# Attention's pair loop written out, and another order of sums and waits in the feed-forward

### What does this kernel compute?

```python
h = concat(cls_tok, cls_token, conv16x16(x) + conv_b) + pos_emb        # 64 x 198 x 192
n = layernorm(h)
q, k, v = n @ Wq.T + bq, n @ Wk.T + bk, n @ Wv.T + bv                 # 12 heads of 16
q, k = rope(q), rope(k)
h = h + softmax(causal(q @ k.T / 4)) @ v @ Wo.T + bo
n = layernorm(h)
patch = gelu(n[:, 6:] @ W1 + b1) @ W2 + b2                            # 192 -> 768 -> 192
cls[i] = gated sum over a few experts of gelu(n[:, i] @ A1[a] + b) @ A2[c] + b
out = h + concat(cls, patch)
```

### What was edited?

In attention the loop of eight iterations is replaced by the same steps written out, on every engine that walks the pairs. In the feed-forward the first tile's down product waits for the low part of each chunk just ahead of that chunk's products, in place of one wait for all six; and VectorE's additions, which stood together at the start of the next pair's step, are split by tile: those of tiles 0 and 1 stand among the copies of the same step, those of tile 2 after the normalisation of the next.

```diff
 def over_pairs(engine, steps, begin=-4):
-    for r in range(begin, 3):
-        steps((0, r))
-    with engine.Fori(0, 8) as g:
-        for r in range(3, 6):
-            steps((g, r))
-    for r in range(27, 34):
+    for r in range(begin, B // 2 + 2):
         steps((0, r))
...
             def down(g, r, t):
                 p = g * 4 + r
-                if t == 0:
-                    pe.wait_ge(s_lo, p * FC + FC)
                 after(pe, s_result, p * TP - TP + t + 1)
                 rows = slice(t * 128, t * 128 + 128)
                 for c in range(FC):
+                    if t == 0:
+                        pe.wait_ge(s_lo, p * FC + c + 1)
...
-            def finish(g, r):
+            def finish(g, r, t):
...
-                for t in range(TP):
-                    dve.wait_ge(s_down, p * TP + t + 1)
...
+                dve.wait_ge(s_down, p * TP + t + 1)
...
             def steps(g, r):
-                if pair_live(*later(g, r, -1)):
-                    finish(*later(g, r, -1))
                 if pair_live(*later(g, r, 2)):
                     normalise(*later(g, r, 2))
+                if pair_live(*later(g, r, -1)):
+                    finish(*later(g, r, -1), 2)
                 if pair_live(*later(g, r, 1)):
-                    for c in range(4):
+                    for c in range(3):
                         high(*later(g, r, 1), c)
+                if pair_live(g, r):
+                    finish(g, r, 0)
+                if pair_live(*later(g, r, 1)):
+                    high(*later(g, r, 1), 3)
                 if pair_live(*later(g, r, 2)):
                     z_low(*later(g, r, 2))
                 if pair_live(*later(g, r, 1)):
                     for c in range(4, FC):
                         high(*later(g, r, 1), c)
+                if pair_live(g, r):
+                    finish(g, r, 1)
                 if pair_live(*later(g, r, 3)):
                     moments(*later(g, r, 3))
```

More of the change, by code:

```diff
@@ L1175, in high @@
                 dve.tensor_copy(hidden_hi[:, r % 2, c, :], hidden[:, c % UB, :]).then_inc(s_hi, 1)
-            def finish(g, r):
+            def finish(g, r, t):
                 p = g * 4 + r
                 y = result[:, r % 2]
-                for t in range(TP):
-                    dve.wait_ge(s_down, p * TP + t + 1)
[L1183 to L1189, removed]
+                dve.wait_ge(s_down, p * TP + t + 1)
+                if t == 0:
+                    after(dve, s_stored[r % 2], (g * 2 + r // 2) * 64)
+                dve.tensor_tensor(y[:, t, :], ps_down[t][:, 0:D], b2[:, :], ALU.add).then_inc(s_sum, 1)
+                dve.wait_ge(s_sum, p * 2 * TP + 2 * t + 1)
+                dve.tensor_tensor(y[:, t, :], y[:, t, :], h[:, r, t, :], ALU.add).then_inc(s_sum, 1)
+                dve.wait_ge(s_sum, p * 2 * TP + 2 * t + 2)
+                dve.tensor_tensor(y[:, t, :], y[:, t, :], ps_down[t][:, D:2 * D], ALU.add).then_inc(s_result, 1)
             def steps(g, r):
-                if pair_live(*later(g, r, -1)):
-                    finish(*later(g, r, -1))
                 if pair_live(*later(g, r, 2)):
                     normalise(*later(g, r, 2))
+                if pair_live(*later(g, r, -1)):
+                    finish(*later(g, r, -1), 2)
                 if pair_live(*later(g, r, 1)):
-                    for c in range(4):
+                    for c in range(3):
                         high(*later(g, r, 1), c)
+                if pair_live(g, r):
+                    finish(g, r, 0)
+                if pair_live(*later(g, r, 1)):
+                    high(*later(g, r, 1), 3)
                 if pair_live(*later(g, r, 2)):
```

### What did one profiled run look like?

The page is one execution under the profiler, slowest core; times in us unless marked ns, Lnnn a source line. Parts: engine busy times, 40 slices in busy tenths (PEclk is TensorE's granted clock), DMA queues, the critical chain, the costliest instruction groups (busy, mean ns, idle before and its releaser), DMA issues. The chain is left out here.

```text
span 1604.3 us, 44631 instructions
## 1 busy us (share of the span) xinstructions
PE 1503.3 (94%) x13094; PEld 1239.9 (77%) x13094; DVE 1163.2 (73%) x6064; ACT 660.1 (41%) x1465; POOL 830.4 (52%) x1950
## 2 busy tenths in 40 slices
PE   5789999999999999999999999999689999999978
PEld 4667777777777777777777777777589999999967
DVE  3578877877768877688676888765268888888851
ACT  1234454444544445444454444533333333333321
POOL 4345655555545555455464556543255656666530
PEclk9799999999989999899898999999989999999989
DMA  5566455655556545575545765452251112111100
GB/s 183 113 122 135 102 112 120 127 123 97 119 110 126 127 97 115 106 132 128 97 100 103 132 134 106 79 83 40 58 174 49 56 44 59 44 52 51 48 27 8
DMA packets 79139, 153.98 MB, mean 96 GB/s; under 512 B 12850, under 2 KB 53465, under 8 KB 78553
## 3 DMA queue, kind: packets, MB, share of 16 engines
q1 hardware_dynamic: 78906, 151.17, 44.2%
HBM read 59.47 MB, written 19.46 MB: 49 GB/s over the span
## 5 line engine op out<-in xcount | busy, mean ns | idle before, releaser
L659 ACT ACTIVATE probsT<-ps_t 128x536 f32<-128x536 f32 x384 | 236.3, 615 | 320.2 <-PE ps_t L550 320.2
L469 PE MATMUL ps_c<-conv_w,x 128*128 128x192 f32 (+1 forms) x1536 | 329.8, 348 | 20.6 <-POOL v L389 13.4
L774 DVE CUSTOM_DVE_ANT_0 junk<-ps_s,mask 128x128 f32<-128x128 f32 x768 | 218.5, 285 | 157.9 <-issue 155.8
L435 POOL TENSOR_TENSOR pool_carrier<-eps 1x1 f32<-1x1 f32 x384 | 70.3, 183 | 412.7 <-ACT probsT L659 412.7
L776 DVE CUSTOM_DVE_ANT_0 junk<-ps_s,mask 70x198 f32<-70x198 f32 x768 | 272.5, 355 | 0.2 <-issue 0.2
L1037 POOL TENSOR_TENSOR hidden_lo<-hidden,hidden_hi 128x384 fp32r<-128x384 f32 x192 | 199.3, 1056 | 133.5 <-DVE hidden_hi L1175 133.5
L469 PEld LDWEIGHTS ps_c<-conv_w,x 128*128 128x128 f32 (+1 forms) x1536 | 231.4, 173 | 47.4 <-issue 23.3
L439 POOL TENSOR_SCALAR_AFFINE_SELECT probsT<-probsT 128x256 f32<-128x256 f32 (+1 forms) x768 | 250.6, 345 | 0.0
L1123 ACT ACTIVATE hidden<-f_ps,b 128x384 f32<-128x384 f32 x192 | 111.8, 582 | 236.1 <-PE f_ps L1072 208.6
L1089 PE MATMUL f_ps<-w_parts,hidden_hi 128*128 128x384 f32 x576 | 182.3, 366 | 15.1 <-DVE result L1189 14.6
L1072 PE MATMUL f_ps<-f_zT,w_hi 128*128 128x384 f32 x576 | 180.0, 340 | 3.5 <-DVE f_zT L1168 3.5
(11 more groups left out here) (154 smaller groups left out, 2963.4 us busy)
## 6 DMA issues: line engine op xcount, KB each, us to landing
x<-in_x SPq DMA_DIRECT2D x64, 594.0 KB, 5.7
qk<-qk_high SPq DMA_DIRECT2D x256, 148.5 KB, 5.7
qk<-qk_low SPq DMA_DIRECT2D x128, 148.5 KB, 7.4
hres<-h SPq DMA_DIRECT2D x32, 384.0 KB, 5.1
f_h<-h_patch SPq DMA_DIRECT2D x32, 288.0 KB, 2.9
out<-result SPq DMA_DIRECT2D x64, 96.0 KB, 1.7
h_patch<-hres SPq DMA_DIRECT2D x64, 91.5 KB
a<-in_a SPq DMA_DIRECT2D x2, 2880.0 KB
```

What stands on the lines that cost most here:

```text
L469: mm = pe.matmul(ps_c[0:rows, t * D:(t + 1) * D], x[:, a, c, at:at + rows], conv_w[:, c, :], start=(c == 0), stop=(c == KC - 1))
L659: act.activation(probsT[:, p_slot(image, p), :, :], ps_t[:, :, 0:T + T1], ACT.Exp, scale=SCALE)\
L774: dve.tensor_tensor_reduce(junk[0:T0, e, 0:T0], ps_s[e][0:T0, 0:T0], mask0[:, :], -1.0, 1e38, ALU.add, ALU.min, negmax[0:T0, a, 0, e, p:p ...
```

### How long did it take before?

| what | value |
|---|---|
| time, median of 3 runs | 1608.75 us (1604.56 to 1609.37) |
| profiled execution, its own time | 1606.04 us |
| its span in the profile | 1604.3 us |
| TensorE (PE) busy | 1503.3 us, 94% |
| VectorE (DVE) busy | 1163.2 us, 73% |
| GpSimd (POOL) busy | 830.4 us, 52% |
| ScalarE (ACT) busy | 660.1 us, 41% |
| granted clock, mean of the span | 0.965 |

### What did the forecast say?

TensorE was taken as the limit in both attention and the feed-forward. Savings of 16 + 22 + 11 = 49 us were to bring 1608.75 us to about 1560 us, with 8 chances in 10 between 1546 and 1582 us.

### Faster or slower?

New time over old: 0.9766, so faster.

The changed kernel takes 1570.88 us (median of 4 runs, 1569.24 to 1574.00) against 1606.65 us of the kernel before in the same comparison: a ratio of 0.9766, 95% interval 0.9737 to 0.9796, some 36 us less. The profiled execution took 1569.24 us, its span is 1567.5 us, with a mean clock of 0.981 (0.965 before).

A forecast was written before the change was run, and what follows sets the result against it.

The forecast's parts named there:

- Attention's two terms: In attention's written-out loop: 16 us of TensorE's gaps gone, and 22 us from the clock no longer halved.
- The idle stretches, 16 us: In attention: TensorE's seven "issue" waits at the scores, one per jump back, go when the loop is written out: 16 us.
- The slow clock, 22 us: In attention: without gaps the clock holds; some 56 us at half clock, 28 us lost if all stretched, estimated 22 us.
- The feed-forward, 11 us: In the feed-forward: with sums early among the copies, TensorE's 14.6 us wait for VectorE's result goes; 11 us counted.
- The wait chunk by chunk: In the feed-forward: the low-parts wait (0.5 us, once), taken chunk by chunk, should not replace the wait for VectorE's result.
- The adverse way: Written-out code on five engines: some thirty fetch stalls of 2.3 us with slow clock, about 1625 us; slower by over 0.3%: 0.04.

### Why the time came out inside the range, and where the prediction missed

The forecast was 1560 us, 49 us less: 16 us for the idle stretches at the jumps of attention's loop, 22 us for the slow clock behind them, and 11 us in the feed-forward. Measured were 1570.88 us and about 36 us less, inside the stated range of 1546 to 1582 us. Attention's two terms came out, the feed-forward's did not; with that term at nothing the same sum gives 1571 us.

**The main cause** of the gain is attention's loop. Written out on all engines, with the feed-forward untouched, the kernel took 1568.25 us against 1604.99 us, as fast as with the whole change (1570.88 us).

**The idle stretches, 16 us: right.** TensorE's idle time over the span fell by 15.0 us, from 101.0 to 86.0 us, with attention's loop alone written out.

**The slow clock, 22 us: right.** The same 13,094 products kept TensorE busy 22.4 us less. That idle time alone is enough for it was shown on straight code: with TensorE made to wait for 1.9 us at each of the same seven places, the clock fell to 0.5 behind five of them and the kernel took 23.6 us more than the changed one, 13.2 us of it idle and 10.8 us longer products. The forecast had reasoned that part of the work does not stretch at half clock; before, windows of 5 us add up to 51 us at half clock, and 22.4 us lost is near half of that. This term differs from run to run: 13 runs of the kernel before took 1597.28 to 1615.74 us, the shorter ones at the higher mean clock (0.972 and 0.961 in these two), while the four of the changed kernel lie within 5 us at 0.980 to 0.981. The Trainium skill, "TensorE: Matmul & The Clock Gate", section "HAM oscillation — how this bites in real kernels", tells of such a pattern, in which waits of some 3 to 5 us each leave the clock halved for the work behind them. The traces agree on the pattern, with 0.50 for some ten microseconds behind a gap of 2.39 us, but not on the length: here waits of 1.3 to 2.5 us were enough, though not each time.

**Whose jump it is: not asked in the forecast, and not TensorE's alone.** With attention written out on TensorE alone the kernel took 1587.99 us, and with TensorE alone left in the loop 1595.58 us; written out on all engines it took 1568.25 us and with all in the loop 1604.99 us. VectorE stops 2.3 us at its own jump, the row maxima come late, and at one such place TensorE waited 1.3 us for them. The two parts, 20 and 27 us, are not additive: in the profiled executions TensorE's idle times of 8.9 and 15.6 us overlap to 15.0 when all engines jump, while the 11.0 and 12.0 us of slow clock add up to 22.4.

**The feed-forward, 11 us: wrong; it gave nothing.** The forecast: TensorE's wait for VectorE's `result` goes once the sums stand early among the copies, only the wait for the low parts could replace it, and VectorE, busy 253.86 of 300 us, has room; so 11 of the 14.6 us were counted as gained, the rest being allowed for a copy held up. The step that failed is this counting: the wait goes, so its time is gained. The wait for `result` did go (14.6 us in 30 pieces to none), and the low parts did not become the limit. What took its place was a wait for `f_zT` of 14.9 us in 30, which no term of the sum had; before it was 3.5 us in two. VectorE had no added work, but its busy time could not show what the order of its work hid. The three tiles' additions, nine of some 0.36 us, had stood between the statistics of a pair and the normalisation that needs GpSimd's reciprocal root. Moved away or behind the normalisation, they left VectorE idle for 1.3 us in every pair, 32.0 us in 25 pairs. VectorE's round grew to TensorE's old pace: 259 us busy and 32 us waiting of 300. Its normalisation and its part of `f_zT` then came late, and TensorE waited for both. This was shown by one swap, the additions of the third tile ahead of the normalisation: the kernel took 1544.48 us against 1570.88 us, the wait for `f_zT` was left in two places only (3.6 us), and the weight loads went from 275.69 to 299.05 us busy of 300. Expected of this swap were 1559 us; it gave about twice that gain, which the next paragraph explains in part.

**The size of such a wait was misread too.** The forecast took 14.6 us, the sum in TensorE's wait row, as the most that could be had. With all waits between pairs gone, the feed-forward's up products ran over 348.6 us (1129.9 to 1478.5) in place of 370.5 us before: 22 us. Products overlap in the record, so a short wait shows as less idle time than it costs, by 0.41 for about 0.65 us at the place looked at. The weight loads, which barely overlap each other, came nearer beforehand: they were free for 20.65 of 300 us, 6.9%, and the matmul row for 11.49 us, 3.8%; with the waits gone, 6.6% more products ran in such a stretch (1,962 for 1,840). The Trainium skill, "TensorE: Matmul & The Clock Gate", section "Architectural detail: the array is 16× 32×32, not 1× 128×128", notes that TensorE can pull weight loads ahead of products in flight. The trace agrees: a weight load of the changed kernel starts at 1303.94 us, while the product that started at 1303.84 runs to 1304.27.

**The wait chunk by chunk** was forecast as harmless, and is: on the swapped kernel one wait for all six chunks took 1546.93 us against 1544.48 us.

**The adverse way**, that straight code on five engines would stall at its fetching some thirty times, did not come: in the changed kernel TensorE was busy 799.46 of 800 us from 200 to 1000 us. Its time of 1625 us was also mis-summed. By the forecast's own price, 38 us for seven stalls with their slow clock, thirty would add some 163 us to 1560 and give about 1720 us; the 2.3 us of idle time alone give 1629. The code moved by the two instruction queues fell from 2.81 to 2.28 MB.

### What carries over to other kernels?

When work is moved away from a place, look at what it was hiding there: an engine's idle time that no row shows, since other work fills it, becomes a wait of its own, here a round trip to GpSimd of 1.3 us. In a pipeline at 96% busy, judge TensorE by its weight loads, or by products in a window, as the matmul rows understate short waits. A loop's jump was paid by three engines of the chain, and on TensorE it was paid twice, as idle time and as slow clock behind it; here writing out TensorE alone gave 17 of the 37 us.

### What did the runs show of the hardware?

A jump back in a loop of about 100 us cost three engines 2.1 to 2.3 us each time (TensorE 15.9 us in seven, VectorE 15.4 us in seven, ScalarE 15.0 us in seven). GpSimd's rows show no such stop.

Idle stretches of TensorE of 1.3 to 2.5 us in otherwise dense work were enough to bring the clock from 2.4 to 1.2 GHz, though not each did so. In one profiled execution of each kernel it fell behind:

- all seven gaps of the kernel before, 1.95 to 2.50 us long, where the low clock lasted 3 to 10 us, 51 us in all;
- four of the seven, 2.0 to 2.3 us long, with TensorE alone in the loop, 24 us in all;
- five of the seven made gaps of 1.9 us in straight code, 20 us in all;
- three of the seven waits of 0.73 to 1.46 us with TensorE alone written out, 24 us in all, 17 of them behind a wait of 1.30 us.
